# One run of half transposes per sparse head, behind the sixth value unit

### Which function is being tuned?

```python
# x: 384 tokens x 1024; 8 heads, 8 experts per head, 2 of them chosen per token
q = einsum('bsd,hpd->bhsp', x, q_w.reshape(H, P, D))
k = einsum('bsd,hpd->bhsp', x, k_w.reshape(H, P, D))
xv = einsum('bsd,hedp->bshep', x, v_w.reshape(H, E, D, P))
v = einsum('bshep,bshe->bhsp', xv, gate_v)              # gated sum over the experts
att = softmax(einsum('bhqp,bhkp->bhqk', q, k) * SCALE)
ctx = einsum('bhqk,bhkp->bqhp', att, v)
weighted = ctx[:, :, :, None, :] * gate_o[..., None]    # zero but for two experts
out = einsum('bshep,hepd->bsd', weighted, o_w.reshape(H, E, P, D))
x = x + out
```

### What does the change do?

In heads 1 to 7 TensorE's transposes of the probabilities move from behind the fourth value unit to behind the sixth (the seventh in head 1), right ahead of the slots' transposes. The slots' transposes go to banks 3 and 4, so that they need no longer wait for the probabilities to be read; the wait for bank 5 goes to the small matmuls that find the slots' rows, and that for banks 5 and 6 to the second output round. ScalarE and VectorE read the probabilities out correspondingly later, behind some of their copies of expert rows, and ScalarE rounds the last value unit ahead of that.

```diff
--- before.py
+++ after.py
@@ -358,7 +358,7 @@
             return x[:, i - 3, :] if i < 6 else y_more[:, i - 6, :]
 
         def turned(g):
-            return bank[(7, 6)[g]][:]
+            return bank[(3, 4)[g]][:]
 
         def by_halves(tile, banks_of):
 
@@ -939,12 +939,12 @@
                 copy_experts(h - 1)
                 hi_ring("v", h, 5)
                 hi_ring("v", h, 6)
+                copy_out(h - 1, 1)
+                hi_ring("v", h, 7)
+                copy_out(h - 1, 3)
                 f_pT_hi_of(h)
-                copy_out(h - 1, 1)
-                copy_out(h - 1, 3)
-                hi_ring("v", h, 7)
+                gcT_of(h - 1)
                 copy_out(h - 1, 5)
-                gcT_of(h - 1)
                 copy_out(h - 1, 7)
                 hi_ring(*(("q", h + 1) if h < FH - 1 else ("d", 0)))
                 copy_out(h - 1, 9)
@@ -1577,13 +1577,13 @@
                     find_experts()
                 f_norm_of(h)
                 gate_values(h, 0, R["v", h, 3] + 1)
-                f_pT_lo_of(h)
                 make_hots(h - 1)
                 if h == 1:
                     dve.wait_ge(experts_known, 3)
                 copy_experts(h - 1)
                 for m in range(0, 6, 2):
                     copy_out(h - 1, m)
+                f_pT_lo_of(h)
                 gcT_of(h - 1)
                 for m in range(6, COPY_BUFS, 2):
                     copy_out(h - 1, m)
@@ -1960,6 +1960,7 @@
 
             def rows_of_slots(h):
                 pe.wait_ge(hots_ready, 2 * (h + 1))
+                pe.wait_ge(f_pT_lo, NT * (h + 1) + 1)
                 for c in range(6):
                     last = pe.matmul(bank[5][:, 0:2 * SLOTS], hot_row[:, c, :], hot_tile[:, c, :], start=c == 0,
                                      stop=c == 5)
@@ -1984,6 +1985,7 @@
                     pe.wait_ge(gcT_dve, h + 1)
                     pe.wait_ge(o_landed, 16 * 8 * (h + 1))
                 if r == 1:
+                    pe.wait_ge(f_pT_lo, NT * (h + 2))
                     pe.wait_ge(rows_known, h + 1)
                 if n >= 2:
                     pe.wait_ge(y_act, act_rows(n - 1))
@@ -2043,12 +2045,12 @@
                 f_scores_of(h)
                 for i in range(1, 4):
                     value_unit(h, i)
-                f_probs_of(h)
                 value_unit(h, 4)
                 value_unit(h, 5)
                 if h == 1:
                     value_unit(h, 6)
-                pe.wait_ge(f_pT_lo, NT * (h + 1))
+                f_probs_of(h)
+                pe.wait_ge(v_gated, 6 * h + 3)
                 pe.wait_ge(slots_landed, 16 * h)
                 pe.wait_ge(gated_rows_ready, 6 * h)
                 slot_turns(h - 1)
```

### Where does the old version spend its time?

How to read it: one execution, slowest core, us unless ns; L and a number is a source line. 1 busy time by engine, 2 the same in 40 slices (tenths; PEclk the granted TensorE clock), 3 DMA queues, 4 the chain that set the end, 5 groups by cost and what they waited for, 6 DMA issues and landing times.

```text
span 811.3 us, 13731 instructions
## 1 busy us (share of the span) xinstructions
PE 803.9 (99%) x4940; PEld 640.2 (79%) x4940; DVE 485.2 (60%) x1110; ACT 369.5 (46%) x599; POOL 459.5 (57%) x297
## 2 busy tenths in 40 slices
PE   8999999999999999999999999999999999999998
PEld 8999998988888779898488488488488488488476
DVE  7998860456565257896555455555555555646545
ACT  5433332466756353343635535535535535535531
POOL 4777776342423426556665665665665665674652
PEclk9999999999999999999999999999999999999999
DMA  8775665622131429533697797697697697697784
GB/s 295 218 206 179 186 181 160 207 78 79 55 103 53 146 87 357 175 121 121 149 270 251 154 284 254 132 282 256 132 273 257 138 269 259 137 260 259 151 225 169
DMA packets 73481, 153.50 MB, mean 189 GB/s; under 512 B 9520, under 2 KB 30640, under 8 KB 73424
## 3 DMA queue, kind: packets, MB, share of 16 engines
q1 hardware_dynamic: 59200, 120.93, 43.4%
q0 software_dynamic: 10944, 24.82, 16.8%
q10 hardware_dynamic: 3280, 6.98, 3.5%
HBM read 122.06 MB, written 37.97 MB: 197 GB/s over the span
## 4 chain that ended last, share of the span: by engine, by line
PE 96%; DVE 2%; DMA 1%; POOL 0%; SPq 0%; issue 0%
PE bank L1652 26%; PE bank L1654 25%; PE bank L1653 25%; PE bank L2004 12%; PE bank L1707 2%; PE bank L1797 2%; PE bank L1772 2%; PE bank L1700 1%; DMA x<-in_x 1%; DVE hT_lo L998 0%; POOL w_lo L548 0%; DVE stats L987 0%; DVE hT_lo L1006 0%; DVE w_lo L1038 0%; PE bank L1964 0%
## 5 line engine op out<-in xcount | busy, mean ns | idle before, releaser
L608 POOL TENSOR_TENSOR w_lo<-w_raw,w_hi 128x1024 fp32r<-128x1024 f32 x67 | 164.6, 2459 | 137.5 <-ACT w_hi L868 130.7
L1652 PE MATMUL bank<-w_hi,hT_hi 128*128 128x512 f32 x480 | 189.8, 395 | 1.0 <-DVE hT_lo L1006 1.0
L1654 PE MATMUL bank<-w_hi,hT_lo 128*128 128x512 f32 x480 | 187.3, 390 | 0.0
L1653 PE MATMUL bank<-w_lo,hT_hi 128*128 128x512 f32 x480 | 187.3, 390 | 0.0
L548 POOL TENSOR_TENSOR w_lo<-w_raw,w_hi 128x1024 fp32r<-128x1024 f32 x39 | 93.1, 2397 | 97.6 <-ACT w_hi L700 90.8
L868 ACT ACTIVATE w_hi<-w_raw 128x1024 fp32r<-128x1024 f32 x84 | 88.7, 1056 | 128.7 <-PE bank L1654 91.7
L1652 PE MATMUL bank<-hT_hi,w_hi 128*128 128x384 f32 x320 | 107.7, 337 | 0.1
L1654 PE MATMUL bank<-hT_hi,w_lo 128*128 128x384 f32 x320 | 106.9, 334 | 0.0
L1653 PE MATMUL bank<-hT_lo,w_hi 128*128 128x384 f32 x320 | 106.9, 334 | 0.0
L1652 PEld LDWEIGHTS bank<-w_hi,hT_hi 128*128 128x128 f32 x480 | 90.5, 189 | 20.7 <-issue 2.0
L1654 PEld LDWEIGHTS bank<-w_hi,hT_lo 128*128 128x128 f32 x480 | 90.1, 188 | 19.1
(11 more groups left out here) (236 smaller groups left out, 1290.0 us busy)
## 6 DMA issues: line engine op xcount, KB each, us to landing
w_raw<-in_units SPq DMA_DIRECT2D x137, 512.0 KB
late<-in_units SPq DMA_DIRECT2D x56, 512.0 KB
w_raw<-in_units SPq DMA_DIRECT2D x16, 256.0 KB
scratch<-slots_scratch SPq DMA_DIRECT2D x7, 512.0 KB, 7.1
scratch<-in_src_row ACTq DMA_DIRECT2D x8, 384.0 KB
scratch<-in_dst_row ACTq DMA_DIRECT2D x8, 384.0 KB
sums_scratch<-zeros SPq DMA_DIRECT2D x1, 1536.0 KB, 8.1
sums_scratch<-x SPq DMA_DIRECT2D x1, 1536.0 KB, 10.7
```

The costliest lines, as they stand in the source:

```text
L608: pool.tensor_tensor(w_lo[:, s, :], w_raw[:, s, :], w_hi[:, s, :].bitcast(fp32), ALU.subtract).then_inc(lo_ready[s], 1)
L1652: pe.matmul(dst, a_hi, b_hi, start=first, stop=False)
L1653: pe.matmul(dst, a_hi, b_lo, start=False, stop=False)
L1654: return pe.matmul(dst, a_lo, b_hi, start=False, stop=last)
```

### What were the times without the change?

| | |
|---|---|
| three runs, us | 812.96, 813.19 (median), 813.9 |
| span of the profiled execution, us | 811.3 |
| TensorE busy | 803.9 us, 99% of the span |
| VectorE, ScalarE, GpSimd busy | 60%, 46%, 57% of the span |
| TensorE on the chain of waits | 96% |
| TensorE's waits for other engines, whole kernel | 1.6, 1.2, 1.0 and 0.2 us, one time each |

### What did the forecast say?

TensorE was taken to set the end. Joining two runs saves 0.20 us in each of 7 heads, 1.4 us at most, taken as 1.2 after waits: 812.0 us, range 811.3 to 813.2.

### Faster or slower?

The edit hardly moved the run time (+0.46%).

The changed kernel took 816.84 us (median of five runs, 816.80 to 817.71) against 813.19 us: a ratio of 1.0046, 95% interval 1.0035 to 1.0058, slower by 3.65 us. The forecast was 812.0 us with a range of 811.3 to 813.2.

What follows compares the result with a forecast made beforehand.

Steps and rivals of the forecast that it cites:

- what it does to TensorE's own stream: TensorE sets the end, busy 99% of the span, so the change's worth is its effect on TensorE's instructions; 1.2 us taken.
- a change of kind less: Per sparse head, one switch from value matmuls to transposes and back goes: 7 heads x 0.20 = 1.4 us at most.
- none of TensorE's waits for other engines stands in a sparse head: TensorE's waits for other engines total a few microseconds in the whole kernel, none of them in a sparse head.
- a run of sixteen half transposes: Between value matmuls, it costs 0.20 us beside its transposes: 0.09 us before it, 0.11 us behind it.
- the three semaphore waits: Between the two groups, among 40 ns transposes where the sequencer has little lead: may eat part of 1.4 us, leaving 1.2.
- The later readout of the probabilities: After the run, ScalarE 1.34 us, VectorE 1.49 us: off the path, two value units (8 us) before the output rounds.
- The other side's strongest way: First sparse head, one unit (4 us): VectorE's copies hold first round 2 us, waits eat the saving; 815.2 us; slower 0.12.
- the forecast's 1.34: Time in us that reading the probabilities out took on ScalarE before the change.

### Why was the prediction wrong?

**The main cause, which the prediction missed: the moved run had been covering a wait for VectorE.** In each of heads 1 to 7 the fifth value unit's third token tile goes to bank 2, out of which VectorE first has to gate the values of the first four experts: four steps in series, 0.35 us each, which can begin only when the fourth unit is done. Before the change the probabilities' transposes, right behind the fourth unit, held up the value matmuls by 0.92 us, and the bank was free 0.6 us before it was needed. With the run behind the sixth unit the matmul was due 0.35 us before VectorE was done and came 0.41 us late, and with the slow restart behind it 0.51 us were lost: the head's period rose from 60.86 to 61.37 us, 3.6 us in seven heads, of 3.65 measured. Moving that run alone in the old kernel gave 816.99 us; putting it back alone in the new one gave 813.34; keeping the change and letting the third tile of that unit come last gave 812.83, with no such wait left. The old kernel, timed beside these three, took 813.13 us.

**The step that failed: "what it does to TensorE's own stream" was taken to be only a change of kind less.** The forecast said that none of TensorE's waits for other engines stands in a sparse head. That was true before the change and is what misled: a wait that shows as zero may be met with 0.6 us to spare, and the change took 0.92 us out from under it. The slack could have been read in the trace of before: VectorE's last gating step of bank 2 ended at 495.60, the matmul that needs it started at 496.19, and the wait between them stands in the code of the value unit.

**A run's cost was sized too small.** The forecast gave a run of sixteen half transposes 0.20 us beside its transposes, from the starts at its two ends (0.09 and 0.11 us). A run of halves pays another 0.15 us (sixteen take 0.65 us until the next instruction starts, 32 take 1.15), which were taken for the transposes' own time: about 0.05 us behind its first pair of halves, and 0.09 us more than the pace of the pairs ahead of the next instruction of another form. One run of 32 halves with the whole block behind it saved 0.34 us a head against the run split by the whole block.

**The saving was lost to the order inside the joined run, for another reason than the forecast's.** It feared the three semaphore waits between the probabilities' transposes and the slots'. They cost nothing: with the whole block moved behind the halves, and these waits still between the two lots, the halves ran on without a gap. What cost 0.18 us was the whole 128 x 128 block between the halves: behind it the 64-row halves started 0.26 us later instead of the 0.08 us after which a value matmul followed it before. By the starts the two runs apart had held the value matmuls up by 0.92 and 0.85 us, and the joined run by 1.75: 0.02 us saved in a head, where 0.20 were forecast. So the joined run, measured with the wait for VectorE gone, gave 812.83 us against 813.13 for the old kernel beside it (ratio 0.9996, 0.9986 to 1.0006): no difference that can be told. The Trainium skill, page "TensorEngine Tiling (Array Packing)", section "Key Properties", states that a change of tiling mode drains TensorE; the trace agrees, with 0.18 us at the switch from a whole block to halves and nothing between the halves of two groups.

**What was right.** The later readout of the probabilities on ScalarE and VectorE stayed off the path, as forecast: the slots' copy ended 6.4 us ahead of the first output round that needs it. The other side's strongest way was named as the first sparse head, where only one value unit lies between; there the copy still ended 2.6 us ahead, and nothing was lost beyond the 0.51 us of the other heads. So the kernel did get slower, to which the forecast gave a chance of 0.12, but not by the way that it had named, and by more than that way's 815.2 us. (ScalarE's reading of the probabilities took 1.23 us from start to end; the forecast's 1.34 adds two rows that overlap, which changes nothing.)

**The busy share was no help.** TensorE showed 99% busy before and after. The Trainium skill, page "Trainium Kernel Development and Optimization", section "Performance Expectations", calls matmul busy time a bad metric for how close a kernel is to roofline, because matmuls are pipelined. The trace agrees that the overlap hides time: seven losses of 0.51 us by the starts appear as 1.7 us of idle time in all.

### What carries over to other kernels?

Work that is moved out of a busy engine's stream may have been covering a wait: ahead of the move, look up every semaphore that the next instructions wait for, and compare its release with the start that needs it; the difference is the slack, and if the moved work is longer than it, the wait appears. Joining two runs of transposes saves what stands at their ends only if nothing of another form stands between them. An experiment that moves one group alone, in the old kernel, tells such an uncovered wait from everything else that came with the change.

### What did the runs show that was not expected?

A run of 64 x 64 half transposes has a fixed price beside the 0.09 us ahead of it and the 0.11 us behind it: sixteen take 0.65 us until the next start, 32 take 1.15, so 0.15 us are paid once per run. With the halves in one run and the whole block behind them, and with the third tile of the fifth unit last, the kernel takes 810.59 us, 0.31% under the one before, although the joined run as first changed, with the whole block between its halves, had shown no gain even with the wait gone (812.83 us).
